# TensorE's steady steps as one loop, with q, k, x and the turned v held once and a new order of a step

## The chip, the cores and the metric

One Trainium2 chip, all 8 cores. Each core runs the same program on its own half of one of four images. The time is that of the slowest core, in microseconds (us) of device time, one launch.

## What is computed

```python
def attention(x, Wq, Wkv, Wo, bo, pos_emb):     # x already normalised
    x = jnp.roll(x, shift=(-4, -4), axis=(1, 2))
    x_inp = x.reshape(nw, 64, 64)               # nw windows of L=64 tokens, 64 channels
    q = x_inp @ Wq                              # 64 -> 8 heads of 64
    k, v = jnp.split(x_inp @ Wkv, 2, axis=-1)
    # q, k, v reshaped (not transposed) to nw, HEADS=8, L=64, DH=64
    sim = jnp.einsum('bhid,bhjd->bhij', q * DH ** -0.5, k) + pos_emb
    out = jnp.einsum('bhij,bhjd->bhid', softmax(sim), v)
    out = out.reshape(nw, 64, 512) @ Wo + bo
    return jnp.roll(out.reshape(b, h, w, c), shift=(4, 4), axis=(1, 2))
# result: x + attention(groupnorm(x, 32 groups)); x is (4, 192, 192, 64) float32
```

The reshape to heads mixes tokens and features: head h of a window holds tokens 8h to 8h+7, each with its 512 features as 8 rows of 64. So a "slice" s of 64 weight columns gives every eighth row of all heads.

## The kernel before

**Tiling.** A core has 24 steps. A step has three tiles (slots), a tile four windows: two sets (the two halves of the core's rows) by two windows. The 64 channels of each set fill half of the 128 partitions, so most products use quarters of the array: four 64x64 products run side by side (CORNERS).

**Stages.** First 18 loads feed the statistics of the group norm. Then, for each step, TensorE does: `project` of v (three tiles, 6 products of 512 f16 columns each, lines 730 to 737), `project` of q and k (L747; eight slices each for a *pair* of steps, 12 products of 384 columns a slice, so four slices of q and four of k a step), and for each tile `scores` (L782), `transposes` of the probabilities (L796, eight 128x128), `weigh` (L815) and, once a step, `output` (L832). Results land in a ring of four pairs of PSUM banks, used strictly in turn. x is split in a high and a low f16 part; each projection is three products.

**The other engines.** VectorE normalises x (L598), copies most of k out of PSUM (L623), adds the position table (L638), takes the row maxima (L647) and sums (L659), inverts (L665) and finishes the output (L678). GpSimd subtracts the maxima (L359), halves one of the two sums (L369), multiplies by the inverse (L378) and makes x's low part (L387). ScalarE reads q (L455), one k in four (L467), v (L479), takes the exponentials (L501), reads the transposed probabilities (L511) and the weighted values (L524), and makes x's high part (L438). v is turned from tokens to head rows by eight SBUF-to-SBUF DMAs a step from SP's queue (`turn_v`, L307), three in flight.

**Order.** Every engine's order is written out by hand, one body a step, unrolled over 24 steps and a last one that drains. Semaphores only count up; TensorE waits on ever higher values, which is why its 24 steps are 24 different pieces of code. x, q and k have two places (for the pair in use and the pair being made), the turned v two places, so that next to nothing is overwritten soon after its last use.

Of the kernel before, what the change touches and what calls it, by code (L numbers as in the profile page):

```python
# [32 lines left out]
P = 128  # L33
# [16 lines left out]
HALF = HEADS // 2  # L50
SET_TOK = TILES * L
SIDE = WIN * SET_TOK
PAIR_TILES = 2 * TILES
PAIR_TOK = 2 * SET_TOK
PAIR_SIDE = 2 * SIDE
PAIRS = 4
V_FLYING = 3
CORNERS = ((0, 0), (1, 1), (0, 1), (1, 0))
# [3 lines left out]
AHEAD = (("v", 0), ("v", 1), ("q", 0), ("k", 0), ("v", 2), ("q", 1), ("k", 1), ("k", 2), ("q", 2), ("q", 3), ("k", 3))  # L62
SLICES_A_STEP = SLICES // 2


def part_ahead(step, which, steps):

    kind, n = AHEAD[which]
    if kind == "v":
        return (kind, step + 1, n) if step + 1 < steps else None  # L70
    pair = step // 2 + 1
    return (kind, pair, n + SLICES_A_STEP * (step % 2)) if 2 * pair < steps else None

FIRST = tuple((kind, 0, n) for kind, n in AHEAD) + tuple((kind, 0, n + SLICES_A_STEP) for kind, n in AHEAD if kind != "v")


def ring_uses(steps):

    uses = list(FIRST)

    def parts(step, first, last):
        for which in range(first, last):
            use = part_ahead(step, which, steps)
            if use is not None:
                uses.append(use)

    def tile(kind, slot):
        if 0 <= slot < TILES * steps:  # L90
            uses.append((kind, slot))

    for step in range(steps + 1):
        slot = TILES * step
        parts(step, 0, 1)
        tile("s", slot)
        parts(step, 1, 2)
        tile("o", slot - 3)
        parts(step, 2, 3)
        tile("t", slot - 2)  # L100

        parts(step, 3, 4)
        tile("s", slot + 1)
        parts(step, 4, 5)
        tile("o", slot - 2)
        parts(step, 5, 6)
        tile("t", slot - 1)
        parts(step, 6, 8)

        tile("s", slot + 2)  # L110
        tile("o", slot - 1)
        parts(step, 8, 11)
        tile("t", slot)
        if step >= 1:
            uses.append(("out", step - 1))
    fills = itertools.accumulate(2 if use[0] == "t" else 1 for use in uses)
    return {use: number for number, use in enumerate(uses)}, dict(zip(uses, fills))


def build(nc, x_ch, x_pairs, x_out, wq, wkv, wo, bo, pos, out):  # L120
    STEPS = x_out.shape[0]
    PAIRS_OF_STEPS = STEPS // 2
# [9 lines left out]
    use_of, fills_of = ring_uses(STEPS)  # L132

    ctx = ExitStack()
    with ctx:
# [43 lines left out]
        e_sb = sb("e_sb", [P, 2, WIN, HEADS, L])  # L179
        avg = e_sb[:, 1, 1].rearrange("p h j -> p (h j)")[:, 0:P]  # L180
        e_half = sb("e_half", [P, HEADS, L // 2])
        probs = sb("probs", [P, 2, HEADS, WIN, L])
        row_max = sb("row_max", [P, WIN, HEADS])
        row_sum = sb("row_sum", [P, WIN, HEADS])
        row_inv = sb("row_inv", [P, 2, WIN, HEADS])

        pt_sb = sb("pt_sb", [P, HEADS, SETS * L])
# [28 lines left out]
        ring_filled = sem("ring_filled")  # L216
        ring_free = [sem(f"ring_free{i}") for i in range(PAIRS)]
        v_turned = [sem(f"v_turned{i}") for i in range(V_FLYING)]
        max_made = sem("max_made")
        sub_made = sem("sub_made")  # L220
        exp_made = sem("exp_made")
        half_made = sem("half_made")
        sum_made = sem("sum_made")
# [8 lines left out]
        def banks_of(use):  # L232
            return ring[use_of[use] % PAIRS]

        def free_of(use):
            return ring_free[use_of[use] % PAIRS]

        def wait_filled(eng, use, but=0):

            wait(eng, ring_filled, fills_of[use] - but)  # L240

        def wait_banks(eng, use):

            wait(eng, free_of(use), 2 * (use_of[use] // PAIRS))

        def wait_read(eng, use, banks=2):

            wait(eng, free_of(use), 2 * (use_of[use] // PAIRS) + banks)

        def wait_turned(eng, steps):  # L250

            for i, turned in enumerate(v_turned):
                wait(eng, turned, 16 * len(range(i, SLICES * steps, V_FLYING)))

        def of_pair(slot, half):
            return 2 * slot + half + 1
# [7 lines left out]
        def wait_x(eng, steps):  # L264

            wait(eng, x_first_made, min(steps, 2))
            wait(eng, x_made, steps - 2)

        def x_cols(step):

            return slice((step % 2) * SIDE, (step % 2 + 1) * SIDE)
# [14 lines left out]
        def _(sp):  # L286
# [43 lines left out]
            for step in range(STEPS):  # L330
# [4 lines left out]
                if step + 1 < STEPS:  # L335
                    turn_v(step + 1)
# [582 lines left out]
```

## Time and profile before

| | us |
|---|---|
| median of 3 runs | 532.09 (528.67 to 548.88) |
| the profiled execution, its own time | 534.58 |
| its span on the slowest core (core 2) | 532.8 |
| spans of the eight cores | 522.6 to 532.8 |

The profiled execution is 1.8 us longer than its slowest core's span and 2.5 us above the median of the runs. Every line below is of core 2. "Busy" is time in which an engine executes; the chain of waits runs back from the last instruction to what released each step of it, and "issue" in it is time for which the profile shows no releaser.

### The profile page before, as it was taken

How to read it: one execution, taken by the hardware profiler on the slowest of the kernel's cores; microseconds unless marked ns; L12 is line 12 of the kernel's file. 1: busy time of each engine (PE TensorE's matmuls, PEld its weight loads, DVE VectorE, ACT ScalarE, POOL GpSimd, SP SyncE). 2: the span in 40 equal slices, each digit the busy share in tenths (PEclk: the TensorE clock that was granted, in tenths of full speed). 3: DMA queues.
4: the chain of work that ended last, by engine and by line, in shares of the span. 5: the costliest groups of instructions: out<-in, count | busy, mean ns of one | idle time of the engine just before them, and what ended most of it. 6: DMA issues, size and time to landing. Idle time of an engine off the chain costs nothing.

```text
span 532.8 us, 31733 instructions; the slowest of 8 cores (522.6 to 532.8 us)
## 1 busy us (share of the span) xinstructions
PE 460.4 (86%) x14074; PEld 347.8 (65%) x14074; DVE 387.6 (73%) x767; ACT 406.3 (76%) x846; POOL 364.7 (68%) x389
## 2 busy tenths in 40 slices
PE   0008889999999899999999999999999999999885
PEld 0003557768777577677777777776777777767774
DVE  2785697867967677777977877776786787686761
ACT  0206779888898688888988898898887889778653
POOL 0002288778777768768877777877877877677882
PEclk9999999999999899999999999999999999999989
DMA  8994542453354252353443345245334325325510
GB/s 205 327 308 90 149 121 64 122 153 86 100 151 107 78 151 70 115 153 82 122 133 101 99 138 135 85 119 156 81 100 136 101 73 151 94 62 152 134 37 17
DMA packets 40713, 64.70 MB, mean 121 GB/s; under 512 B 5632, under 2 KB 36352, under 8 KB 40576
## 3 DMA queue, kind: packets, MB, share of 16 engines
q1 hardware_dynamic: 40256, 61.88, 41.4%
q8 instruction: 111, 1.82, 1.5%
q10 hardware_dynamic: 320, 0.79, 0.6%
q14 instruction: 26, 0.21, 0.1%
HBM read 20.19 MB, written 4.72 MB: 47 GB/s over the span
## 4 chain that ended last, share of the span: by engine, by line
PE 79%; DMA 5%; issue 5%; POOL 4%; ACT 3%; DVE 2%; POOLq 0%; SPq 0%; ACTq 0%; DVEq 0%
PE ring L747 18%; PE ring L815 14%; PE ring L796 13%; PE ring L782 13%; PE ring L832 12%; PE ring L736 10%; DMA k_sb<-x_ch 5%; POOL e_in L359 2%; DVE stats L574 1%; POOL probs L378 1%; ACT q_sb L455 1%; ACT v_tok L479 1%; POOL e_half L369 1%; PE ring L719 0%; ACT e_sb L501 0%
## 5 line engine op out<-in xcount | busy, mean ns | idle before, releaser
L359 POOL TENSOR_TENSOR e_in<-s_pos,row_max 128x512 f32<-128x512 f32 x144 | 148.4, 1046 | 43.1 <-DVE row_max L647 40.0
L378 POOL TENSOR_TENSOR probs<-e_sb,row_inv 128x512 f32<-128x512 f32 x144 | 147.4, 1046 | 0.8 <-DVE row_inv L665 0.8
L747 PE MATMUL ring<-x_hl,w_qkv 64*64 64x384 f16 x2304 | 120.3, 327 | 8.5 <-issue 6.9
L638 DVE TENSOR_TENSOR s_pos<-ring,pos_up 128x512 f32<-128x512 f32 x144 | 92.4, 683 | 24.0 <-PE ring L782 23.9
L524 ACT ACTIVATE o_sb<-ring 128x512 f32<-128x512 f32 x144 | 79.1, 609 | 39.2 <-PE ring L815 38.5
L479 ACT ACTIVATE v_tok<-ring 128x512 f32<-128x512 f32 x144 | 78.9, 608 | 26.8 <-PE ring L736 21.2
L501 ACT ACTIVATE e_sb<-e_in 128x512 f32<-128x512 f32 x144 | 92.3, 665 | 8.1 <-POOL e_in L359 8.1
L369 POOL TENSOR_TENSOR e_half<-e_sb 128x256 f32<-128x256 f32 x72 | 52.8, 733 | 65.2 <-ACT e_sb L501 65.0
L815 PEld LDWEIGHTS ring<-pt_sb,v_sb 64*64 64x64 f32 x4608 | 76.6, 135 | 29.6 <-issue 28.0
L815 PE MATMUL ring<-pt_sb,v_sb 64*64 64x64 f32 x4608 | 86.4, 221 | 8.7 <-issue 6.9
L647 DVE TENSOR_REDUCE row_max<-s_pos 128x8 f32<-128x512 f32 x144 | 93.2, 675 | 0.0
L623 DVE COPY k_sb<-ring 128x384 f32<-128x384 f32 x144 | 71.2, 550 | 29.8 <-PE ring L747 29.8
L782 PEld LDWEIGHTS ring<-k_sb,q_sb 64*64 64x64 f32 x4608 | 79.2, 136 | 17.2 <-issue 12.3
L747 PEld LDWEIGHTS ring<-x_hl,w_qkv 64*64 64x64 f16 x2304 | 62.3, 107 | 37.6 <-issue 18.1
L782 PE MATMUL ring<-k_sb,q_sb 64*64 64x64 f32 x4608 | 83.4, 221 | 3.0 <-issue 1.7
L455 ACT ACTIVATE q_sb<-ring 128x384 f32<-128x384 f32 x192 | 82.3, 515 | 4.3 <-PE ring L747 4.3
L796 PE MATMUL ring<-ident,probs 128*128 128x128 f32 x576 | 80.4, 283 | 5.4 <-POOL probs L378 4.3
L511 ACT ACTIVATE pt_sb<-ring 128x512 f32<-128x512 f32 x144 | 81.8, 650 | 2.0 <-PE ring L796 2.0
L796 PEld LDWEIGHTS ring<-ident,probs 128*128 128x128 f32 x576 | 62.7, 143 | 26.5 <-issue 19.9
L832 PE MATMUL ring<-o_sb,w_out 64*64 64x192 f32 x1536 | 68.2, 325 | 1.8 <-ACT o_sb L524 1.2
L832 PEld LDWEIGHTS ring<-o_sb,w_out 64*64 64x64 f32 x1536 | 59.0, 133 | 7.6 <-issue 4.7
L678 DVE SCALAR_TENSOR_TENSOR y_sb<-ring,bo_sb,res 128x192 f32<-128x192 f32 x48 | 17.8, 412 | 62.3 <-PE ring L832 62.3
(39 smaller groups left out, 281.8 us busy)
## 6 DMA issues: line engine op xcount, KB each, us to landing
v_sb<-v_tok SPq DMA_DIRECT2D x192, 192.0 KB
k_sb<-x_ch SPq DMA_DIRECT2D x18, 512.0 KB, 8.8
x_in<-x_pairs SPq DMA_DIRECT2D x12, 384.0 KB, 4.0
res<-x_out SPq DMA_DIRECT2D x24, 192.0 KB, 3.5
out<-y_sb SPq DMA_DIRECT2D x24, 192.0 KB, 3.7
k_sb<-wkv ACTq DMA_DIRECT2D x2, 256.0 KB, 10.7
k_sb<-wq ACTq DMA_DIRECT2D x2, 128.0 KB, 8.9
e_in<-pos SPq DMA_DIRECT2D x2, 128.0 KB, 9.0
```

The costliest lines, as they stand in the source:

```text
L359: pool.tensor_tensor(e_in[:, w], s_pos[:, w], row_max[:, w, :, None].broadcast_to([P, HEADS, L]), ALU.subtract).then_inc(sub_made, 1)
L378: pool.tensor_tensor(probs[:, par, :, w, :], e_sb[:, par, w], row_inv[:, par, w, :, None].broadcast_to([P, HEADS, L]), ALU.mult).then_inc( ...
L455: nc.scalar.activation(head_rows(q_sb, pair, st, s), tokens_of(banks_of(use)[st]), ACT.Copy).then_inc(free_of(use), 1)
L479: nc.scalar.activation(v_tok[:, step % 2, :, tile, st, :], banks_of(use)[st][:, :].rearrange("p (s d) -> p s d", d=DH), ACT.Copy, scale=1. ...
L501: nc.scalar.activation(e_sb[:, slot % 2, w], e_in[:, w], ACT.Exp, scale=1.0 / SIM_UP).then_inc(exp_made, 1)
L638: nc.vector.tensor_tensor(s_pos[:, w].rearrange("p h (t s) -> p h t s", s=SLICES), banks_of(use)[w][:, :].rearrange("p (h s t) -> p h t s" ...
L647: nc.vector.reduce_max(row_max[:, w], s_pos[:, w], AX.X).then_inc(max_made, 1)
L747: last = mm(banks_of(use)[st][w * DH:(w + 1) * DH, 0:PAIR_TOK], w_qkv[r, w_part, col:col + DH], x_hl[r, pair % 2, x_part].rearrange("p (a ...
L782: last = mm(banks_of(use)[w][st * L:(st + 1) * L, h * L:(h + 1) * L], q_sb[r, pair % 2, st, tile, h, :], k_sb[r, pair % 2, st, tile, h, :] ...
L796: last = nc.tensor.transpose(banks_of(use)[half][:, h * P:(h + 1) * P], probs[:, slot % 2, half * HALF + h].rearrange("p w j -> p (w j)"), ...
L815: last = mm(banks_of(use)[w][st * DH:(st + 1) * DH, h * L:(h + 1) * L], v_sb[r, step % 2, h, tile, st, :], pt_sb[r, h, st * L:(st + 1) * L ...
L832: last = mm(banks_of(use)[st][w * C:(w + 1) * C, 0:SET_TOK], w_out[r, s, :], o_sb[r, s, w].rearrange("p a h t -> p (a h t)"), start=s == 0 ...
```

## The change

TensorE's steps 2 to 22 become the body of one hardware loop of 21 rounds; steps 0, 1 and 23 to 25 stay unrolled (the drain is two steps long instead of one). So that each round is the same code, semaphores that TensorE waits on are taken down again after the wait (`take_banks`: wait for 2, subtract 2), and each use of a bank pair has a fixed pair (PLACES) in place of the strict turn. q, k, x and the turned v are held once. q and k are made per step: a `project` of q or k now covers two slices of one step, 24 products of 192 columns, where it was 12 of 384. v is turned in two chunks (tile 0, tiles 1 and 2), eight DMAs each. A transpose takes 64 partitions (one set) and yields 64 columns: 16 a tile instead of 8. v_tok, e_sb, row_inv and probs get a third place. The order of a step is new on all engines: `output` and two of the three `weigh` and `transposes` come a step later, all q and k projections lie in one run, and VectorE reads two of the three v tiles (it read none) and two k uses a step, ScalarE one v tile, four q and two k uses. Before the first step only step 0's q and k are projected, not a pair's.

```diff
-AHEAD = (("v", 0), ("v", 1), ("q", 0), ("k", 0), ("v", 2), ("q", 1), ("k", 1), ("k", 2), ("q", 2), ("q", 3), ("k", 3))
-SLICES_A_STEP = SLICES // 2
+AHEAD = (("q", 0), ("k", 0), ("v", 0), ("q", 1), ("k", 1), ("k", 2), ("q", 2), ("q", 3), ("k", 3), ("v", 1), ("v", 2))
+
+FIRST = (("v", 0, 0), ("v", 0, 1), ("q", 0, 0), ("k", 0, 0), ("v", 0, 2), ("q", 0, 1), ("k", 0, 1), ("q", 0, 2), ("k", 0, 2),
+         ("q", 0, 3), ("k", 0, 3))
+
+PLACES = (0, 3, 1, 2, 3, 0, 2, 1, 3, 0, 2, 3, 1, 0, 2, 3, 1, 0, 2, 3, 1)
...
-        x_in = sb("x_in", [P, XBUF, PAIR_SIDE])
-
-        x_hl = sb("x_hl", [P, 2, 2, PAIR_SIDE], F16)
-
-
-        q_sb = sb("q_sb", [P, 2, SETS, PAIR_TILES, HEADS, L])
-        k_sb = sb("k_sb", [P, 2, SETS, PAIR_TILES, HEADS, L])
-
-        v_tok = sb("v_tok", [P, 2, SLICES, TILES, SETS, DH])
-        v_sb = sb("v_sb", [P, 2, HEADS, TILES, SETS, DH])
-
-        stage_flat = k_sb[:, :, :, :, :, :].rearrange("p a b c h n -> p (a b c h n)")
-        stage = [stage_flat[:, i * CHUNK:(i + 1) * CHUNK] for i in range(STAGES)]
-        w_f = stage_flat[:, STAGES * CHUNK:STAGES * CHUNK + 3 * INNER]
+        x_in = sb("x_in", [P, XBUF, SIDE])
+
+        x_hl = sb("x_hl", [P, 2, SIDE], F16)
+
+
+        q_sb = sb("q_sb", [P, SETS, TILES, HEADS, L])
+        k_sb = sb("k_sb", [P, SETS, TILES, HEADS, L])
+
+        v_tok = sb("v_tok", [P, 3, SLICES, TILES, SETS, DH])
+        v_sb = sb("v_sb", [P, HEADS, TILES, SETS, DH])
...
+            def turn_v(step, chunk):
+
+                first, end = CHUNKS_OF_V[chunk]
+                for tile in range(first, end):
+                    wait_passed_on(sp, ("v", step, tile))
+                wait_filled(sp, ("o", TILES * (step - 1) + end - 1))
                 for s in range(SLICES):
-                    piece = SLICES * step + s
-                    turned = v_turned[piece % V_FLYING]
-                    wait(sp, turned, 16 * (piece // V_FLYING))
-                    sp.dma_start(v_sb[s:P:SLICES, step % 2].rearrange("p h a b d -> p h (a b d)"),
-                                 v_tok[:, step % 2, s].rearrange("p a b d -> p (a b d)")).then_inc(turned, 16)
+                    turned = v_turned[chunk][s % V_FLYING]
+                    wait(sp, turned, 16 * (s // V_FLYING))
+                    sp.dma_start(v_sb[s:P:SLICES, :, first:end].rearrange("p h a b d -> p h (a b d)"),
+                                 v_tok[:, step % 3, s, first:end].rearrange("p a b d -> p (a b d)")).then_inc(
+                                     turned, 16)
...
+            for step in range(1, STEPS + 2):
+                load_x(step + XBUF)
+                if step < STEPS:
+                    turn_v(step, 0)
+                if 2 <= step:
+                    if step - 2 < STEPS - 1:
+                        wait_passed_on(sp, ("out", step - 2))
+                    else:
+                        sp.wait_ge(y_last, SETS)
+                    store_y(step - 2)
+                    if step < STEPS:
+                        load_residual(step)
+                if step < STEPS:
+                    turn_v(step, 1)
...
+                read_o(slot - 4, 0)
+                read_o(slot - 4, 1)
                 exps(slot - 1, 0)
+                high_part(step + 1)
                 read_pt(slot - 3, 0)
                 read_pt(slot - 3, 1)
-                read_v(part(step, 0))
-                exps(slot - 1, 1)
-                read_v(part(step, 1))
-                read_o(slot - 3)
-                read_q(part(step, 2))
-
+                exps(slot, 1)
+
+                exps(slot, 0)
+                read_o(slot - 3, 0)
+                read_o(slot - 3, 1)
+                read_pt(slot - 2, 1)
                 read_pt(slot - 2, 0)
-                read_pt(slot - 2, 1)
-                exps(slot, 0)
-                exps(slot, 1)
-                high_part(step + 4)
-                read_v(part(step, 4))
-                read_o(slot - 2)
-                read_q(part(step, 5))
-
+                read_q(part(step, 0))
+                read_k(part(step, 1))
+                exps(slot + 1, 1)
+                read_q(part(step, 3))
+                read_k(part(step, 5))
+                read_q(part(step, 6))
+
+                read_q(part(step, 7))
+                exps(slot + 1, 0)
+                read_o(slot - 2, 1)
+                read_o(slot - 2, 0)
+                read_pt(slot - 1, 1)
                 read_pt(slot - 1, 0)
-                read_pt(slot - 1, 1)
-                exps(slot + 1, 0)
-                read_o(slot - 1)
-                exps(slot + 1, 1)
-                read_q(part(step, 8))
-                read_q(part(step, 9))
-                read_k(part(step, 10))
+                exps(slot + 2, 1)
+                read_v(part(step, 9))
...
+            def release_scores(slot):
+
+                if not is_slot(slot):
+                    return
+                for made in add_made:
+                    dve.wait_ge(made, slot + 1)
+                dve.sem_inc(free_of(("s", slot)), 2)
...
+                add_positions(slot, 1)
                 add_positions(slot, 0)
-                add_positions(slot, 1)
+                maxima(slot, 1)
+                release_scores(slot)
+                sums(slot - 1, 1)
                 maxima(slot, 0)
                 sums(slot - 1, 0)
-                maxima(slot, 1)
-                sums(slot - 1, 1)
                 inverses(slot - 1)
 
-                read_k(part(step, 3))
+                add_positions(slot + 1, 1)
                 add_positions(slot + 1, 0)
-                add_positions(slot + 1, 1)
+                maxima(slot + 1, 1)
+                release_scores(slot + 1)
+                maxima(slot + 1, 0)
+                finish(step - 2)
                 sums(slot, 0)
-                maxima(slot + 1, 0)
-                maxima(slot + 1, 1)
                 sums(slot, 1)
                 inverses(slot)
-                read_k(part(step, 6))
-
-                read_k(part(step, 7))
+
                 add_positions(slot + 2, 0)
                 add_positions(slot + 2, 1)
+                read_v(part(step, 2))
+                release_scores(slot + 2)
+                read_k(part(step, 4))
+                maxima(slot + 2, 1)
+                maxima(slot + 2, 0)
+                read_k(part(step, 8))
+                sums(slot + 1, 1)
                 sums(slot + 1, 0)
-                maxima(slot + 2, 0)
-                maxima(slot + 2, 1)
-                sums(slot + 1, 1)
+                normalise(step + 2)
                 inverses(slot + 1)
-                finish(step - 1)
+                read_v(part(step, 10))
...
+            def take_banks(use):
+
+                if use in taken_over:
+                    pe.wait_ge(free_of(use), 2)
+                    pe.sem_inc(free_of(use), -2)
...
+                for s in (2 * n, 2 * n + 1):
+                    col = (INNER if kind == "k" else 0) + s * DH
+                    for i, (x_part, w_part) in enumerate(PARTS):
+                        for st, w in CORNERS:
+                            r = slice(st * C, (st + 1) * C)
+                            of_slice = banks_of(use)[st][w * DH:(w + 1) * DH, 0:2 * SET_TOK].rearrange(
+                                "p (a s n) -> p s a n", s=2, n=L)[:, s % 2]
+                            last = mm(of_slice, w_qkv[r, w_part, col:col + DH],
+                                      x_hl[r, x_part].rearrange("p (a w n) -> p w a n", w=WIN, n=L)[:, w],
+                                      start=i == 0, stop=i == len(PARTS) - 1)
...
-                for half in range(2):
-                    for h in range(HALF):
-                        last = nc.tensor.transpose(banks_of(use)[half][:, h * P:(h + 1) * P],
-                                                   probs[:, slot % 2, half * HALF + h].rearrange("p w j -> p (w j)"),
-                                                   ident[:, :])
-                    last.then_inc(ring_filled, 1)
+                pe.wait_ge(norm_made, WIN)
+                pe.sem_inc(norm_made, -WIN)
+                take_banks(use)
+                for h in range(HEADS):
+                    for st in range(SETS):
+                        r = slice(st * L, (st + 1) * L)
+                        last = nc.tensor.transpose(banks_of(use)[st][:, h * L:(h + 1) * L],
+                                                   probs[r, slot % TILES, h].rearrange("p w j -> p (w j)"), ident[r, r])
+                last.then_inc(ring_filled, 1)
...
+            def work(step):
                 slot = TILES * step
+                scores(slot)
+                weigh(slot - 4)
+                transposes(slot - 3)
+
+                scores(slot + 1)
+                output(step - 2)
+                weigh(slot - 3)
+                transposes(slot - 2)
+
+                scores(slot + 2)
                 project(part(step, 0))
-                scores(slot)
                 project(part(step, 1))
-                weigh(slot - 3)
                 project(part(step, 2))
-                transposes(slot - 2)
-
                 project(part(step, 3))
-                scores(slot + 1)
                 project(part(step, 4))
-                weigh(slot - 2)
                 project(part(step, 5))
-                transposes(slot - 1)
                 project(part(step, 6))
                 project(part(step, 7))
-
-                scores(slot + 2)
-                weigh(slot - 1)
                 project(part(step, 8))
+                weigh(slot - 2)
                 project(part(step, 9))
+                transposes(slot - 1)
                 project(part(step, 10))
-                transposes(slot)
-                output(step - 1)
+
+            pe.wait_ge(out_loaded, OUT_LOADS * 16)
+            for step in range(FULL):
+                work(step)
+            with nc.Fori(0, STEPS - 1 - FULL, 1, engines=(mybir.EngineType.PE,), head_slot={mybir.EngineType.PE: 0}):
+                work(FULL)
+            for step in range(STEPS - 1, STEPS + LAG):
```

## Rows read from the trace of the kernel before

**Rows 1.** The page: busy time, share of the span, instructions of each engine.
```profile
PE 460.4 (86%) x14074; PEld 347.8 (65%) x14074; DVE 387.6 (73%) x767; ACT 406.3 (76%) x846; POOL 364.7 (68%) x389
```

**Rows 2.** The steady stretch of 20 steps as one window: busy time of each engine, clock.
```profile
core 2: us, PE busy (x) PEld busy (x) DVE busy (x) ACT busy (x) POOL busy (x), PEclk, DMA share, GB/s
93.40:481.10 387.70, 373.85 (x11660) 284.07 (x11657) 298.09 (x597) 328.92 (x693) 299.16 (x317) 1.00 0.41 113
```

**Rows 3.** The chain of waits over one steady step: start, length, what.
```profile
248.27 2.83 PE ring L832 x64
251.10 0.75 PE ring L736 x6
251.85 1.09 PE ring L782 x64
252.94 0.76 PE ring L736 x6
253.70 1.09 PE ring L815 x64
254.79 0.49 PE ring L747 x12
255.27 1.02 PE ring L796 x8
256.30 0.61 PE ring L747 x12
256.91 0.93 PE ring L782 x64
...
263.23 0.93 PE ring L815 x64
264.16 0.97 PE ring L747 x23
265.13 0.47 issue
...
267.44 2.76 PE ring L832 x64
```

**Rows 4.** The page: the queue that fetches instructions, packets and bytes.
```profile
q8 instruction: 111, 1.82, 1.5%
```

**Rows 5.** The same queue in 77.5:88.7 and then in 172:186.
```profile
q8 instruction: 4, 0.07, 2.3%
...
q8 instruction: 3, 0.05, 1.7%
```

**Rows 6.** TensorE's products in order, around its longest stop.
```profile
177.24 1.16 PE L815 MATMUL ring<-pt_sb,v_sb 64*64 64x64 f32 x64
178.22 0.32 PE L747 MATMUL ring<-x_hl,w_qkv 64*64 64x384 f16 x1
181.02 1.17 PE L747 MATMUL ring<-x_hl,w_qkv 64*64 64x384 f16 x11 [2.48 <-issue]
```

**Rows 7.** Groups of the steady stretch 93.4:481: busy, mean ns | idle before, releasers.
```profile
L747 PE MATMUL ring<-x_hl,w_qkv 64*64 64x384 f16 x1920 | 101.8, 327 | 6.9 <-issue 6.9
L638 DVE TENSOR_TENSOR s_pos<-ring,pos_up 128x512 f32<-128x512 f32 x120 | 77.0, 683 | 14.5 <-PE ring L782 14.5
L815 PE MATMUL ring<-pt_sb,v_sb 64*64 64x64 f32 x3840 | 71.8, 221 | 6.1 <-issue 6.1
L455 ACT ACTIVATE q_sb<-ring 128x384 f32<-128x384 f32 x159 | 68.3, 514 | 3.8 <-PE ring L747 3.8
L479 ACT ACTIVATE v_tok<-ring 128x512 f32<-128x512 f32 x120 | 65.7, 607 | 23.4 <-PE ring L736 19.1 <-DMA v_sb<-v_tok 4.3
L623 DVE COPY k_sb<-ring 128x384 f32<-128x384 f32 x120 | 59.4, 551 | 23.3 <-PE ring L747 23.3
```

**Rows 8.** SP's issues in order over one step: start, length, count.
```profile
264.26 7.79 SPq L307 DMA_DIRECT2D v_sb<-v_tok  x8
272.10 1.68 SPq L295 DMA_DIRECT2D out<-y_sb  x1
273.82 0.43 SPq L291 DMA_DIRECT2D res<-x_out  x1
```

**Rows 9.** The chain from the first projections to the first scores.
```profile
49.28 0.82 ACT x_hl L438 x2
50.11 0.77 ACT q_sb L455 x2
...
52.63 1.64 ACT q_sb L455 x4
54.27 0.77 ACT k_sb L467 x2
55.03 0.78 ACT q_sb L455 x2
...
57.08 1.64 ACT q_sb L455 x4
58.71 0.78 ACT k_sb L467 x2
59.49 0.25 issue
59.73 1.20 PE ring L782 x64
```

More of the change, by code:

```diff
@@ L120, in build, with part, out @@
-def build(nc, x_ch, x_pairs, x_out, wq, wkv, wo, bo, pos, out):
+    return (kind, step + 1, n) if step + 1 < steps else None
+def ring_uses(steps):
+    def part(step, which):
+        return part_ahead(step, which, steps)
+    def tile(kind, slot):
+        return (kind, slot) if 0 <= slot < TILES * steps else None
+    def out(step):
+        return ("out", step) if 0 <= step < steps else None
+    order = [(use, (n + 1) % PAIRS) for n, use in enumerate(FIRST)]
+    for step in range(steps + LAG):
+        slot = TILES * step
+        row = (
+                tile("s", slot), tile("o", slot - 4), tile("t", slot - 3), tile("s", slot + 1), out(step - 2),
+                tile("o", slot - 3), tile("t", slot - 2), tile("s", slot + 2), part(step, 0), part(step, 1),
+                part(step, 2), part(step, 3), part(step, 4), part(step, 5), part(step, 6), part(step, 7),
+                part(step, 8), tile("o", slot - 2), part(step, 9), tile("t", slot - 1), part(step, 10),
+        )
+        order += [(use, pair) for use, pair in zip(row, PLACES) if use is not None]
+    number = {use: n for n, (use, _) in enumerate(order)}
+    after, latest = {}, {}
+    for use, pair in order:
+        if pair in latest:
+            after[latest[pair]] = use
+        latest[pair] = use
+    return number, dict(order), after
@@ L232, in banks_of, with wait_filled, wait_passed_on @@
         def banks_of(use):
-            return ring[use_of[use] % PAIRS]
+            return ring[pair_of[use]]
         def free_of(use):
[L236 to L256, printed above, removed]
+            return ring_free[pair_of[use]]
+        def wait_filled(eng, *uses):
+            wait(eng, ring_filled, max((use_of[use] + 1 for use in uses if use in use_of), default=0))
+        def wait_passed_on(eng, *uses):
+            wait_filled(eng, *(after[use] for use in uses))
         def is_slot(slot):
@@ L519, in read_o @@
                 use = ("o", slot)
-                wait_filled(act, use)
-                if tile == 0 and step >= 1:
-                    wait_filled(act, ("out", step - 1))
-                for w in range(WIN):
-                    nc.scalar.activation(o_sb[:, :, w, tile].rearrange("p s h t -> p h s t"),
-                                         banks_of(use)[w][:, :].rearrange("p (h s t) -> p h s t", h=HEADS, s=SLICES),
-                                         ACT.Copy).then_inc(free_of(use), 1)
@@ L676, in finish @@
                 wait(dve, y_stored[par], 16 * (step // 2))
+                made = free_of(use) if step < STEPS - 1 else y_last
                 for st in range(SETS):
@@ L870, in by_channel, with by_step @@
     return half.reshape(-1, C).T
[L873 removed]
+def by_step(half):
     windows = by_window(half)
[L876 to L878 removed]
+    steps = windows.shape[1]
+    return np.ascontiguousarray(windows.transpose(1, 0, 6, 2, 3, 5, 4).reshape(steps, P, SIDE))
 def by_output(half):
```

392 lines of the change are left out of this document (156 added, 236 removed).

## Prediction

> **What bounds the kernel now.** I read the page's first line, then the steady stretch as one window, then the chain of waits inside it. The page has TensorE busy longest, 460.4 us [rows 1]. From the end of step 1 (93.4) to that of step 21 (481.1) lie 20 steps, 387.7/20 = 19.39 us a step; in them TensorE is busy 373.85, that is 18.69 a step, ScalarE 16.45, GpSimd 14.96, VectorE 14.90, at the full clock of 2.4 GHz [rows 2]. The chain of a steady step is TensorE from one `output` to the next, with a single other piece, 0.47 of "issue" [rows 3]. So a step lasts as long as TensorE's work and its own stops. Adding the pieces of such a step without that stop gives 18.29 us: output 2.76; v 3 x 0.75; scores 1.09, 0.93, 0.93; weigh 1.09, 1.09, 0.93; q and k 5.2 in all; transposes 3 x 1.02 [rows 3]. The other 1.1 us of 19.39 are stops and their edges. The stops that the groups name are "issue": 6.9 us ahead of L747 and 6.1 ahead of L815 in 20 steps, 0.65 a step [rows 7].
>
> **What "issue" is.** The instruction queue moved 111 packets, 1.82 MB, for 28,148 loads and products [rows 1, 4]: 16.4 KB or about 256 instructions a packet, and 128 products with their loads. Scores and a weigh together are such a block, and TensorE eats it in 0.93 + 0.93 = 1.86 us [rows 3]. Four packets come within 11.2 us where it is hurried, three intervals, so one in at most 3.7 us; in the 14 us around the longest stop there are only three [rows 5], and the products stop for 2.48 us in the middle of a q slice, with nothing else to wait for [rows 6]. So TensorE is at times starved of instructions.
>
> **TensorE's work in a step of the new kernel.**
> - *Array shape.* After a product of another shape the next group is longer: scores 1.09 after v against 0.93, a q slice 0.61 after transposes against 0.49 [rows 3], 0.12 to 0.16. Ahead of the transposes there is a cost too: eight of 128 columns take 1.02; output's 16 groups of four, 192 columns each, take 2.76, so 128 columns take 0.115 and eight 0.92, which leaves 0.10. One excursion out of the 64x64 shape and back costs 0.25. Before there are six a step (three v, three transposes). After, transposes have 64 rows and 128 columns like v, and v, transposes, v stand in a row, so four: -0.5.
> - *Transposes.* 64 f32 columns in a group side by side last 0.93/16 = 0.058 (scores, rows 3). A tile now has 16 products of 64 columns. If the two sets run side by side: 8 x 0.058 = 0.47; if one after the other: 0.93, no gain on 0.92. The v products are the nearest row, of the same shape and with the same two sets: six of 512 columns in 0.75, where 512 columns at 2.4 GHz last 0.213 and six in a row would be 1.28. They run in pairs. I take 0.47: 3 x -0.45 = -1.35. The upper bound is 0.
> - *q and k.* Columns stay the same, groups double: 3 of 384 columns in 0.49 (0.163 each, columns 0.160) become 6 of 192 at 0.083. That is +0.01 to 0.02 a use, with output's excess of 0.0125 a group +0.07. I take +0.02 x 8 = +0.15.
> - *Waits.* Each use of the ring has a wait and a subtraction; many stand together ahead of the first scores and two of the weighs. No row shows subtractions. Same-shape neighbours, which have waits now, lose nothing (0.93 after 0.93, rows 3); a place with many waits shows 0.25 of issue [rows 9]. Bounds 0 to 3 x 0.25; I take 0.3. The jump back is in this too.
>
> Sum 18.29 - 0.5 - 1.35 + 0.15 + 0.3 = 16.9 us.
>
> **The others.** VectorE gets four reads of v and loses two of k. A k read of 384 is 59.4/120 = 0.495; a PSUM read of 512 is nearest to the position add, 77.0/120 = 0.64 [rows 7]. 14.90 + 2.57 - 0.99 = 16.5. ScalarE loses four v reads (65.7/120 = 0.55) and gets two more of 384 (68.3/159 = 0.43) [rows 7]: 16.45 - 2.2 + 0.9 = 15.1. GpSimd stays at 15.0. SP issues 16 turning DMAs a step instead of eight. Eight with three in flight take 7.79, the store 1.68, the residual 0.43 [rows 8]. At that pace 2 x 7.79 + 2.1 + the load of x, priced as the residual, 0.4 = 18.1. But a piece now carries one or two thirds of the bytes, and the first two issues in such a row go out as fast as SP can make them; at 0.53 each (what of 7.79 is issue can't be seen in the row, so I use half) it is 10 to 11. I take SP as just inside. Its cover: chunk 1 may start when the third weigh is done, some 2 us into a step, and is wanted at some 14; chunk 0 has longer.
>
> The two copies that become one bring waits: the reads of new q and k may start only after this step's third scores, and the next scores only after the last read. In a step of 17 us the third scores end near 9, then nine uses in 5 us; ScalarE has 12 reads and an exponential there, 12 x 0.43 + 0.64 = 5.8, VectorE v0, k1, k3 and the adds, 2 x 0.64 + 4 x 0.495 + 1.3 = 4.6 with two maxima between. The weigh, two v and a transpose behind them (0.93 + 0.75 + 0.47 + 0.75) cover what is left. It fits, without much room.
>
> **The step and the sum.** TensorE 16.9, VectorE 16.5. Of today's 1.1 of stops the fetch's 0.65 goes if the loop's code stays on the chip, 0.45 stays, and two engines near their limit in turn cost more than one; I estimate 0.35. That gives 17.7, 1.7 less than 19.39. Steps 1 to 21 gain 21 x 1.7 = 35.7. At the start the chain of reads from 49.28 to 59.49 loses 8 q reads (0.41 each), four k reads (1.55) and 0.82 of x [rows 9]: 5.7; VectorE's eight k reads run beside it. Bounds 3 to 6. Behind: step 22 has q and k now and costs 2.9 more than today's, step 23 3.5 less, and the drain is a chain through GpSimd that keeps its length: 0. From the profiled execution's 534.6: 534.6 - 35.7 - 5.7 = 493; it stood 2.5 above the median, so 491 on the median's scale.
>
> **Rivals.**
> - *The loop fetches again, slower.* A step has 1,412 loads and products and some 50 waits, 5.7 blocks. Place: the jump back. If a round finds its code gone, each step needs 5.7 packets at up to 3.7 us [rows 5] = 21.1, and a stop at the jump like those seen, 1 to 2.5 [rows 6]. That decides as soon as the fetches of a step exceed 19.4. 21 x (1.7 to 3.5) with the start's gain: 560 to 600, likeliest 595. For it: the queue of before is never seen far ahead, as a stop of 2.48 shows; more code than now is wanted per us. Against: nothing in the trace jumps back, so no row bears on it, and the misses seen are all of code that runs for the first time.
> - *A cover breaks, T near 18.5.* SP at the present pace gives 18.1; or transposes gain nothing, since each now loads 128 columns for 64 that stream: PE 18.25 and T 18.8. Eight transposes in 0.92 load 128 columns and stream 128, so the row cannot tell which of the two sets the pace. 21 x 0.6 to 0.9 less: 507 to 514.
> - *No change.* Readers of PSUM late in the long run of q and k give back all: T of 19.1 and more, 521 to 540.
>
> By the Trainium skill (Runtime: NRT & Kernel Launch, Instruction fetch mechanics) a taken branch whose target is outside the present two pages forces a fetch before anything goes on, which would be the first rival and some 595. The same section gives TensorE room for 2048 instructions, by which a body of 1,460 stays and the forecast holds. No row here shows either. By the skill's TensorE: Matmul & The Clock Gate, LDWEIGHTS (loading the stationary operand), a load of 128 columns lasts 128/1.2 = 107 ns; eight in turn would be 0.86, and the step near 18.8.
>
> **Chances.** Forecast (474 to 500) 0.56; a broken cover (500 to 521) 0.21; no change (521 to 543) 0.09; fetching again 0.14. The lower end has both bounds at their best: T 16.9, 21 x 0.8 less than the forecast. With 474 to 524 about two in ten are outside. 2% is about what a measurement here can tell from no change. Faster by over 2% 0.77, same 0.09, slower 0.14.
>
> **What would show it.** Right: some 35 packets of the instruction queue instead of 111; no "issue" ahead of q and weigh inside rounds 3 to 22; transposes of a tile in 0.5 to 0.6; first scores near 54; 17.7 from output to output, TensorE and VectorE both above 90% busy. Wrong: packets at 5 or 6 a step and a stop once a round (first rival); transposes at 0.9, or `weigh` waiting for the turning DMA (second); TensorE waiting for ScalarE or VectorE reads in the q and k run (third).

## Result and profile after

The changed kernel takes 500.45 us (median of 4, 499.71 to 502.46) beside 531.19 for the kernel before on the same chip: a ratio of 0.9442 (0.9391 to 0.9493), 30.7 us less. The forecast was 491, in a range of 474 to 524. In some executions half of the chip is granted a lower clock and the time is longer; the ratios of this document, with their 95% intervals, leave those out, the medians do not. The profiled execution has a span of 498.6 us on its slowest core, against 532.8 before.

The page of the changed kernel: busy time of each engine, and the queue that fetches instructions.
```profile
PE 425.6 (85%) x16954; PEld 364.8 (73%) x16954; DVE 418.8 (84%) x814; ACT 378.2 (76%) x798; POOL 365.7 (73%) x390
...
q8 instruction: 23, 0.38, 0.3%
```
There are 2,880 more products than in [rows 1], TensorE is busy 35 us less, and 111 packets of instructions [rows 4] have become 23. In 117:450, some 20 rounds, the view of the queues has no line of this one at all: every packet belongs to code that runs for the first time, and the jump back asks for none.

Nineteen steady steps as one window, beside [rows 2]:
```profile
core 2: us, PE busy (x) PEld busy (x) DVE busy (x) ACT busy (x) POOL busy (x), PEclk, DMA share, GB/s
117.32:439.51 322.19, 322.19 (x13418) 279.96 (x13414) 309.60 (x609) 293.10 (x629) 288.55 (x305) 1.00 0.47 128
```
A step is 322.19/19 = 16.96 us. TensorE is shown busy for all of it. VectorE has 16.3 a step, ScalarE 15.4, GpSimd 15.2. Here are pieces of such a step in TensorE's order (start, length, line, what; compare [rows 3]):
```profile
252.34 0.71 PE L778 MATMUL ring<-ident,probs 64*128 64x64 f32 x16
252.98 1.16 PE L763 MATMUL ring<-k_sb,q_sb 64*64 64x64 f32 x64
...
259.24 1.19 PE L728 MATMUL ring<-x_hl,w_qkv 64*64 64x192 f16 x48
260.36 0.82 PE L714 MATMUL ring<-w_qkv,x_hl 64*128 64x512 f16 x6
261.11 3.23 PE L728 MATMUL ring<-x_hl,w_qkv 64*64 64x192 f16 x144
264.29 1.16 PE L799 MATMUL ring<-pt_sb,v_sb 64*64 64x64 f32 x64
...
266.04 0.65 PE L778 MATMUL ring<-ident,probs 64*128 64x64 f32 x16
266.53 0.81 PE L714 MATMUL ring<-w_qkv,x_hl 64*128 64x512 f16 x6
```
From start to start a transpose takes 0.64 where the array's shape changes behind it and 0.49 between two v; two q and k uses take 1.12, six 3.18. No line of this step ends in a wait.

**Where the 34.2 us of span went** (core 2 of both kernels, by the starts of scores in TensorE's order). These are, of the changed kernel, the first scores, those of step 3, and those of the last tile:
```profile
54.05 2.04 PE L763 MATMUL ring<-k_sb,q_sb 64*64 64x64 f32 x122 [1.44 <-PEq L701]
...
114.65 1.16 PE L763 MATMUL ring<-k_sb,q_sb 64*64 64x64 f32 x64
...
463.16 1.16 PE L763 MATMUL ring<-k_sb,q_sb 64*64 64x64 f32 x64
```
And of the kernel before, the last two of these (its first scores are in [rows 9]):
```profile
113.44 1.16 PE L782 MATMUL ring<-k_sb,q_sb 64*64 64x64 f32 x64
...
509.79 1.99 PE L782 MATMUL ring<-k_sb,q_sb 64*64 64x64 f32 x64
```
- To the first scores: 59.73 to 54.05, -5.7.
- From there to step 3: 53.71 to 60.60, +6.9 (the ramp).
- From there to the last tile's scores: 396.35 to 348.51, -47.8.
- From there to the end: 23.0 to 35.4, +12.4 (the drain).

The steady part gained more than was forecast, and both ends gave some of it back.

The ramp in TensorE's order, the changed kernel's step 2, which is the loop's first round:
```profile
101.76 0.62 PE L763 MATMUL ring<-k_sb,q_sb 64*64 64x64 f32 x25
103.73 0.81 PE L763 MATMUL ring<-k_sb,q_sb 64*64 64x64 f32 x39 [1.35 <-issue]
...
110.44 0.45 PE L799 MATMUL ring<-pt_sb,v_sb 64*64 64x64 f32 x12
111.80 1.03 PE L799 MATMUL ring<-pt_sb,v_sb 64*64 64x64 f32 x52 [0.91 <-issue]
```
It stops in the middle of operations, at 25 of the 64 products of a `scores` and at 12 of the 64 of a `weigh`, as in [rows 6]; this is code that runs for the first time. The instruction queue in the ramp, 54.05:114.65 of the changed kernel and then 59.73:113.44 of the kernel before:
```profile
q8 instruction: 14, 0.23, 1.7%
...
q8 instruction: 12, 0.20, 1.6%
```
That is 60.60/14 = 4.33 us a packet and 53.71/12 = 4.48.

The drain in TensorE's and SP's order:
```profile
466.58 2.10 PE L799 MATMUL ring<-pt_sb,v_sb 64*64 64x64 f32 x64 [2.25 <-PEq L701]
...
473.10 7.90 SPq L284 DMA_DIRECT2D v_sb<-v_tok  x8
...
476.85 1.14 PE L799 MATMUL ring<-pt_sb,v_sb 64*64 64x64 f32 x64
...
483.23 1.99 PE L799 MATMUL ring<-pt_sb,v_sb 64*64 64x64 f32 x64 [4.60 <-PEq L701]
...
490.76 4.66 PE L814 MATMUL ring<-o_sb,w_out 64*64 64x192 f32 x64 [1.24 <-issue]
```
Its windows:
```profile
465.00:475.00 10.00, 6.94 (x180) 6.28 (x184) 3.81 (x9) 5.36 (x11) 7.05 (x8) 0.66 0.37 103
475.00:485.00 10.00, 5.40 (x196) 5.23 (x188) 1.43 (x4) 2.69 (x6) 2.04 (x2) 0.79 0.36 94
485.00:499.00 14.00, 7.90 (x153) 6.61 (x147) 0.74 (x2) 3.21 (x6) 0.00 (x0) 0.62 0.09 30
```
SP begins the last step's chunk 1 of v only when the third weigh of the step before has let go of `v_sb`, and has eight DMAs in 7.9 us to issue. In a steady step the run of q and k covers that; the last step projects nothing for a next one. TensorE waits 4.6 us for them. In the windows it is little busy and its granted clock is between 0.62 and 0.79, where it was 1.00 in the steady part, so partly 1.2 GHz. It falls for the first time ahead of that wait: the weigh at 466.58, behind a wait of 2.25, lasts 2.10 instead of 1.11. The one at 476.85 is back at 1.14; behind the 4.6 a weigh lasts 1.99, and output 4.66 instead of 2.78. In the kernel before, the clock of the last 13 us was 0.98, and that of the 10 us ahead of them 0.89. The new order also leaves more work behind the last scores: five weighs and four tiles of transposes, where the kernel before has four and three.

### The profile page after: what moved, and what is told of

Read it like the earlier page. It is cut to its first block and busy times, and to the rows that moved or that the text cites. A ratio compares the mean times of both kernels' runs of the same rounds, so it can differ in the third digit from the quotient of the medians.

```text
span 498.6 us, 38223 instructions; the slowest of 8 cores (493.2 to 498.6 us)
## 1 busy us (share of the span) xinstructions
PE 425.6 (85%) x16954; PEld 364.8 (73%) x16954; DVE 418.8 (84%) x814; ACT 378.2 (76%) x798; POOL 365.7 (73%) x390
## 5 line engine op out<-in xcount | busy, mean ns | idle before, releaser
L728 PE MATMUL ring<-x_hl,w_qkv 64*64 64x192 f16 x4608 | 107.6, 244 | 6.3 <-issue 4.0
L728 PEld LDWEIGHTS ring<-x_hl,w_qkv 64*64 64x64 f16 x4608 | 95.6, 107 | 19.8 <-issue 18.4
L799 PEld LDWEIGHTS ring<-pt_sb,v_sb 64*64 64x64 f32 x4608 | 80.8, 139 | 16.6 <-issue 13.4
L763 PEld LDWEIGHTS ring<-k_sb,q_sb 64*64 64x64 f32 x4608 | 75.0, 136 | 19.4 <-issue 16.2
L462 ACT ACTIVATE pt_sb<-ring 128x512 f32<-128x512 f32 x144 | 78.4, 603 | 2.5 <-PE ring L778 2.3
L576 DVE TENSOR_SCALAR v_tok<-ring 128x512 f32<-128x512 f32 x92 | 59.2, 685 | 13.8 <-PE ring L714 12.5
L714 PE MATMUL ring<-w_qkv,x_hl 64*128 64x512 f16 x432 | 60.0, 385 | 0.5 <-PEq L701 0.5
L559 DVE COPY k_sb<-ring 128x384 f32<-128x384 f32 x100 | 50.6, 548 | 8.7 <-PE ring L728 8.6
L778 PE MATMUL ring<-ident,probs 64*128 64x64 f32 x1152 | 51.5, 231 | 2.4 <-PEq L701 2.3
L778 PEld LDWEIGHTS ring<-ident,probs 64*128 64x128 f32 x1152 | 44.6, 142 | 10.3 <-issue 2.6
```

The costliest lines, as they stand in the source:

```text
L728: last = mm(of_slice, w_qkv[r, w_part, col:col + DH], x_hl[r, x_part].rearrange("p (a w n) -> p w a n", w=WIN, n=L)[:, w], start=i == 0, s ...
L763: last = mm(banks_of(use)[w][st * L:(st + 1) * L, h * L:(h + 1) * L], q_sb[r, st, tile, h, :], k_sb[r, st, tile, h, :], start=True, stop=True)
L778: last = nc.tensor.transpose(banks_of(use)[st][:, h * L:(h + 1) * L], probs[r, slot % TILES, h].rearrange("p w j -> p (w j)"), ident[r, r])
L799: last = mm(banks_of(use)[w][st * DH:(st + 1) * DH, h * L:(h + 1) * L], v_sb[r, h, tile, st, :], pt_sb[r, st, h, :], start=True, stop=True)
```

## Experiments

All are timed beside the kernel before on the same chip.

**The same order, written out.**
```diff
-            with nc.Fori(0, STEPS - 1 - FULL, 1, engines=(mybir.EngineType.PE,), head_slot={mybir.EngineType.PE: 0}):
-                work(FULL)
+            for step in range(FULL, STEPS - 1):
+                work(step)
```


> The changed kernel with its 21 loop rounds written out; every engine's order, buffers and waits stay. Theory (the loop's gain is that its code is fetched once): 5.7 instruction packets a step are fetched again, at 3.4 to 3.7 us each, so a step lasts 19.5 to 21 us instead of 16.96, the instruction queue moves about 135 packets instead of 23, and the kernel takes 555 to 590 us, slower than the kernel of before. Rival (fetching is hidden and the gain is that of shapes and order): a step within 0.3 us of 16.96, 500 to 508 us.

638.34 us (636.1 to 640.0), ratio 1.1996 (1.1907 to 1.2086). Twenty steps on core 0 as one window, the queue's row, and a piece of TensorE's order:
```profile
120.42:596.07 475.65, 370.58 (x14136) 309.55 (x14132) 331.69 (x637) 312.27 (x659) 304.24 (x320) 1.00 0.36 94
...
q8 instruction: 113, 1.85, 1.8%
...
317.51 0.94 PE L728 MATMUL ring<-x_hl,w_qkv 64*64 64x192 f16 x36 [1.48 <-issue]
```
23.78 us a step, with 113 packets in 475.65 us: 4.21 us a packet. The theory is right in kind, and the rival is out. But step and time lie above the 19.5 to 21 and 555 to 590 that were expected, since a packet takes 4.21 and not 3.4 to 3.7. It made me read the kernel before the same way. Its queue in the window of [rows 2]:
```profile
q8 instruction: 91, 1.49, 1.7%
```
387.70/91 = 4.26 us a packet. So it looks as if the kernel before, with TensorE 96% busy, already went at the pace of its instructions. The next two runs bear this out.

**Transposes of whole tiles in the changed kernel.**
```diff
-                for h in range(HEADS):
-                    for st in range(SETS):
-                        ... nc.tensor.transpose(banks_of(use)[st][:, h * L:(h + 1) * L], probs[r, ..., h], ident[r, r])
+                for half in range(2):
+                    for h in range(HEADS // 2):
+                        ... nc.tensor.transpose(banks_of(use)[half][:, h * P:(h + 1) * P], probs[:, ...], ident[:, :])
```


> The changed kernel with the 8 transposes of 128x128 per tile of before in place of 16 of 64 rows. Theory (two transposes of 64 rows run side by side, and the shape is that of v, so three of the changes of shape go too): a tile's transposes rise from 0.65 to about 1.05 us, the ones between the two v tiles from 0.49 to 1.1; TensorE's step 16.96 + 0.4 + 0.4 + 0.6 = 18.3 to 18.5, 21 steps of it +28 to +32 us, 528 to 533 us. Rival (a transpose is paced by its 128 loaded columns, the gain lies elsewhere): step within 0.5 us of 16.96, 500 to 511 us.

528.43 us, ratio 0.9916 (0.9884 to 0.9948): within 2% of the kernel before, and as the theory expected. TensorE's order on core 1:
```profile
259.85 0.82 PE L715 MATMUL ring<-w_qkv,x_hl 64*128 64x512 f16 x6
260.61 1.09 PE L778 MATMUL ring<-ident,probs 128*128 128x128 f32 x8
261.63 0.82 PE L715 MATMUL ring<-w_qkv,x_hl 64*128 64x512 f16 x6
```
A step is 18.36 (output at 266.41, then at 284.77), also as expected, so the transposes by sets with their saved shape changes are worth 18.36 - 16.96 = 1.40, and the rest of 19.39 - 16.96 = 2.43, that is 1.03, is there without them. TensorE is again busy all the time: next to nothing is left of the 1.1 of stops of before. The transposes are those of before here, so it is not shorter transposes that ended these stops. Nor is it the new order alone, which has stops again when it is written out: it is the loop.

**Transposes by sets in the kernel before, alone.**
```diff
+                for h in range(HEADS):
+                    for st in range(SETS):
+                        ... nc.tensor.transpose(banks_of(use)[st][:, h * L:(h + 1) * L], probs[r, slot % 2, h], ident[r, r])
-                wait_filled(act, use, 1 - half)
+                wait_filled(act, use)
```


> The kernel of before with nothing changed but the transposes, now 16 a tile of 64 rows. Theory: TensorE's work falls by 3 x 0.38 = 1.1 us a step, 24 x 1.1 = 27 us, but 48 more loads and products a step are fetched and some of it comes back as stops for instructions; 507 to 518 us. Rival (fetch takes all of it, since the stops sit where the products are short): 525 to 533 us, with more issue time ahead of the products than the 13 us of before.

545.8 us (541.3 to 550.8) beside 533.01 (527.73 at the lowest): no gain at all, and more likely a loss; no ratio was taken. The time lies outside both ranges: the rival's stops for instructions came, and its 525 to 533 was too low still. The edit has a second effect: ScalarE reads a tile only when all 16 transposes are done, and a weigh waits for both reads. TensorE's groups, its waits in 95:490, a window of 19 steps and the queue in it, all of core 4:
```profile
L796 PE MATMUL ring<-ident,probs 64*128 64x64 f32 x960 | 44.4, 231 | 3.4 <-issue 3.4
...
PE ring L814 <- issue: 15.3, 18, 3.0
...
PE ring L831 <- ACT q_sb L455: 5.4, 12, 0.5
...
110.18:489.97 379.79, 345.48 (x11591) 263.54 (x11591) 284.50 (x569) 315.42 (x664) 286.39 (x303) 0.99 0.40 110
...
q8 instruction: 91, 1.49, 1.8%
```
The transposes did get shorter, and TensorE is busy 18.18 a step instead of 18.69, but the step is 19.99. It has 48 more loads and products, 91 packets for 19 steps where there were 91 for 20, and 379.79/91 = 4.17 us a packet. What the transposes saved came back as "issue": 30.2 us in the four largest groups of waits, where the kernel before has 13.0 in two [rows 7]. Another 0.3 us a step is a wait for ScalarE's reads of q, 5.4 us in all, so not the whole loss is the fetch's.

**Two steps a round.**
```diff
-            with nc.Fori(0, STEPS - 1 - FULL, 1, ...):
+            with nc.Fori(0, (STEPS - 1 - FULL) // 2, 1, ...):
                 work(FULL)
+                work(FULL)
```
(and step 22 written out)

> The changed kernel with two steps in a round: 10 rounds of two steps, step 22 written out. The body has 11.5 packets of 256 instructions instead of 5.7. Theory (a round is quick because all its code is still there from the round before, which needs room for it; the body of one step fits): two steps don't fit, each round fetches its 11 or 12 packets, the queue moves some 130 to 140 packets, a step lasts 20 to 24 us, the kernel 560 to 640 us. Rival (the loop itself keeps the fetch ahead, whatever its length): about 30 packets, 499 to 504 us.

670.54 us (669.48 to 675.94), ratio 1.2654 (1.2599 to 1.2709). The queue's row, and output in TensorE's order on core 0:
```profile
q8 instruction: 142, 2.33, 1.6%
...
303.13 2.95 PE L814 MATMUL ring<-o_sb,w_out 64*64 64x192 f32 x63
...
326.61 2.77 PE L814 MATMUL ring<-o_sb,w_out 64*64 64x192 f32 x62
...
354.30 3.23 PE L814 MATMUL ring<-o_sb,w_out 64*64 64x192 f32 x63
```
A body of 2 x 5.7 packets is fetched anew each round: 23.5 us for the step without the jump, as in the written-out kernel, and 27.7 for the one with it. The theory holds, with a step and a time above its 20 to 24 and 560 to 640. So a round with its jump costs some 4 us more than two steps without one where the target is gone, and a jump costs nothing where the body is 5.7 packets. Not all of the 4 need be the jump's own: the round shown moves 12 packets and not 11.4, which is 2.5 us at 4.2 a packet, and the granted clock is 0.88 in its second step. By the Trainium skill (Runtime: NRT & Kernel Launch, Instruction fetch mechanics) TensorE has room for 2048 instructions. By that a body of some 1,460 stays and one of 2,920 doesn't, with which both kernels agree. The same section has a taken branch to a target outside the present two pages force a fetch; the changed kernel jumps back over 5.7 pages without one, so the measurement decides against it.

**A third step written out.**
```diff
-FULL = 2
+FULL = 3
```


> The changed kernel with one more step written out ahead of the loop (steps 0 to 2, the loop is steps 3 to 22, 20 rounds). Theory (the ramp loses 6.9 us against the kernel of before because steps 0, 1 and the first round fetch their code; a step that fetches lasts 23.1 where a resident one lasts 16.96): one more such step, +6 to +7 us, 506 to 508 us, 28 or 29 instruction packets, and the step from the third to the fourth output about 23 us. Rival (the ramp is long because of the softmax chain and empty stages, not of fetching): +0 to +1 us, 500 to 502 us.

555.59 us beside 550.4 for the kernel before, instead of 506 to 508: on that chip TensorE's granted clock lay at 0.85 to 0.91 on all cores, and for the kernel before at 0.89 to 0.95 on half of them, so the ramp can't be read from it. Once more on another chip, beside the changed kernel itself:

> The same kernel as in the run before, with steps 0 to 2 written out, since in that run TensorE was granted 0.85 of its clock on half of the chip in every execution, that of the kernel before too. Theory (a step that fetches its code lasts some 23 us where a resident one lasts 16.96): +6 to +7 us on the changed kernel run beside it, 28 or 29 instruction packets. Rival (the ramp is the softmax chain's, not the fetch's): +0 to +1 us.

> The changed kernel once more, on the same chip as the runs beside it, to compare with them. 499 to 503 us where the kernel before takes 530 to 533; step 16.96.

506.31 us (ratio 0.9541, 0.947 to 0.9613) and 498.41 (0.9392, 0.9324 to 0.946): 7.9 us for one step more outside the loop, a little over the 6 to 7 of the theory and far from the rival's 0 to 1. Its page has 29 packets, 6 more; output in TensorE's order on core 6:
```profile
96.19 3.43 PE L814 MATMUL ring<-o_sb,w_out 64*64 64x192 f32 x64
...
120.71 3.23 PE L814 MATMUL ring<-o_sb,w_out 64*64 64x192 f32 x63
...
141.58 2.78 PE L814 MATMUL ring<-o_sb,w_out 64*64 64x192 f32 x64
158.54 2.78 PE L814 MATMUL ring<-o_sb,w_out 64*64 64x192 f32 x64
```
24.5, 20.9, then 16.96 from the first round that repeats. From output to output, code that runs for the first time costs 4 to 7.5 us more than its repeats. The same cost is in the ramp, whose +6.9 goes with its two packets more than before, 14 and not 12; that the fetch is all of the 6.9 was not measured by itself.

**The last step's v in a place of its own** (no wait for the weigh of the step before, both chunks turned ahead of the store).
```diff
-                wait_filled(sp, ("o", TILES * (step - 1) + end - 1))
+                if step < STEPS - 1:
+                    wait_filled(sp, ("o", TILES * (step - 1) + end - 1))
+                place = v_last if step == STEPS - 1 else v_sb
```


> The changed kernel with the last step's turned v in a place of its own (so its DMAs wait for no weigh), issued ahead of the store. Theory (the drain is 12 us longer than that of before because the one place of the turned v exposes the turn, 4.6 us, and TensorE, waiting, falls to half its clock): the wait of 4.6 us ahead of the weigh of the last step's second tile goes, and 5 to 10 us of the time, 490 to 496 us. Rival (the drain is the softmax chain's own): no change beyond 1 us.

498.69 us, ratio 0.9383 (0.9324 to 0.9443). On core 4:
```profile
462.47 16.66 SPq L288 DMA_DIRECT2D stage_all<-v_tok  x16
...
481.41 1.99 PE L806 MATMUL ring<-pt_sb,stage_all 64*64 64x64 f32 x64 [3.81 <-PEq L707]
```
The time missed its 490 to 496 and is that of the changed kernel within 2 us. The wait only shrank, from 4.60 to 3.81: with three transfers in flight SP issues one in 16.66/16 = 1.04 us. So eight in flight in that step:

> As the run with the last step's turned v in a place of its own, but the last step's eight DMAs of a chunk may all be in flight, not three. There the last of 24 turning DMAs landed at 481, 1.04 us each, and TensorE waited 3.8 us for it at half its clock after. Theory (in the drain SP's pace sets the end): issues of 0.6 us each end near 472, the wait goes, and with it the half clock in the last weighs and output: 488 to 494 us. Rival (the DMAs' own rate or the softmax of the last tile sets the end): 496 to 499 us.

494.51 us, ratio 0.932 (0.9285 to 0.9356). On core 2:
```profile
461.22 13.00 SPq L289 DMA_DIRECT2D stage_all<-v_tok  x16
...
481.88 1.16 PE L807 MATMUL ring<-pt_sb,stage_all 64*64 64x64 f32 x64 [1.27 <-PEq L708]
484.28 4.36 PE L822 MATMUL ring<-o_sb,w_out 64*64 64x192 f32 x64 [1.24 <-issue]
```
The weighs are back at full clock, output on this core isn't. 494.51 is just above the 488 to 494 expected and under both kernels; again, beside the changed kernel on one chip:

> The kernel with the last step's turned v in its own place and eight DMAs in flight once more, beside the changed kernel. Theory (the drain's exposed turn and the half clock that follows cost 6 us): 5 to 7 us below the changed kernel of the same chip. Rival (the gain was the chip's): within 2 us of it.

493.88 us (0.9314, 0.9246 to 0.9382), 4.5 less than the changed kernel's 498.41. The expected 5 to 7 was a little too much; the rival's 2 at most is ruled out. The last scores and the last output on its slowest core, core 4, with a span of 491.2:
```profile
463.35 1.16 PE L770 MATMUL ring<-k_sb,q_sb 64*64 64x64 f32 x64
...
485.14 2.83 PE L822 MATMUL ring<-o_sb,w_out 64*64 64x192 f32 x64 [1.24 <-issue]
```
Here output is at full clock too, as on all cores but one, and the drain lasts 491.2 - 463.35 = 27.9 us, where it was 35.4 in the changed kernel (34.4 on this chip) and 23.0 before.

**Two of the three parts of a projection** (leaves out the product of the high part of x with the low part of the weights).
```diff
-PARTS = ((0, 0), (1, 0), (0, 1))
+PARTS = ((0, 0), (1, 0))
```


> The changed kernel with two products in each projection instead of three: the product of x's high part with the weights' low part is left out. TensorE's work in a step falls by 8 x 0.17 (q and k) + 3 x 0.21 (v) = 2.0 us, to 14.9 to 15.0; VectorE has 16.3 us of work a step, ScalarE 15.4, GpSimd 15.2. Theory (TensorE alone sets the step, the others have the slack their busy times show): the step falls until VectorE sets it, 16.3 to 16.5 us, the kernel 488 to 491 us. Rival (the order ties ScalarE and GpSimd in as well): no shorter than 16.8 us a step, 496 to 500 us.

495.14 us, ratio 0.9303 (0.9263 to 0.9343). A window on core 3:
```profile
150.00:400.00 250.00, 238.93 (x9692) 202.40 (x9686) 244.08 (x489) 229.99 (x502) 230.19 (x245) 1.00 0.48 133
```
From output at 248.37 to that at 264.77 are 16.40 us, as expected, with VectorE at 244.08/250 = 98%. So VectorE is 0.56 us behind TensorE in the changed kernel and bounds next. The kernel's time missed its 488 to 491, with 491.22 at the lowest. In the profiled execution, of 503.16, the two slowest cores ran at a mean clock of 0.90 and 0.91; the other six had spans of 484.9 to 490.2.

## Why the prediction was right, and where it was wrong

- **TensorE's work of 16.9: right** (16.96). The pieces hold too: transposes in pairs, 0.49 to 0.64 a tile (0.5 to 0.6 forecast), q and k 0.53 a use (0.51). The sum hides two terms that were off: transposes and shapes together gave 1.40 and not 1.35 + 0.5, and q and k with their waits cost less than 0.15 + 0.3, since with whole transposes the step is 18.36 beside the 18.29 of clean work before. By the Trainium skill (TensorE: Matmul & The Clock Gate, LDWEIGHTS (loading the stationary operand)) a load of 128 columns would last 107 ns, and eight pairs, by an estimate from that, 0.86; 0.49 speaks against that here.
- **VectorE, ScalarE, GpSimd: right** within 0.3 (16.3, 15.4, 15.2 against 16.5, 15.1, 15.0). SP's 16 issues take 5.91 + 5.45 = 11.4 us in a step, and with the store, the residual and the load of x 13.0, more than the 10 to 11 but inside the step; in the steady part no cover broke.
- **The start: right.** 5.7 forecast, 5.7 measured.
- **"0.45 of the stops stays", and 0.35 for coupling: wrong.** Both are nothing: T is 16.96 and not 17.7. I had given to the fetch only the idle time that the groups call "issue", 0.65 of 1.1. The window divided by its packets gives 4.55 packets at 4.26 a step. The two written-out variants go at 4.21 and 4.17, whatever their work, and with the loop in and the transposes as before, 1.03 of the 1.1 goes: all of 19.39 was the fetch's pace. It also explains why the transposes alone gave nothing: the expectation of 507 to 518 made the same mistake once more.
- **"From step 1 on each step gains 1.7", and the end priced at 0: wrong.** Steps that run their code once are at 20 to 24.5, since the new order has 5.7 packets where the old had 4.55: +6.9 in the ramp. The drain cost +12.4. I had called it a chain through GpSimd that keeps its length; much of it is a turn of v whose cover, q and k of a next step, is absent in the last step, and TensorE's clock. A place of its own and more in flight give back 4.5 of the time; on the profiled core, with the clock full to the end, the drain is 27.9. What the 4.8 left above the 23.0 of before is made of wasn't separated: the weigh and the tile of transposes more behind the last scores, the later output and the code written out for the last steps are candidates.
- **The refetching rival (0.14): did not come**: no packet from 117 to 450 us. It was real with twice the body. The price per packet, at most 3.7 from one hurried stretch, was too low for a sustained rate: 4.2. By the prediction's own terms (21.1 and up to 2.5 for the jump) its upper end would have been some 615, not 600. The page has 23 packets in all; the 35 of the forecast came with no working.
- **The cover of v, second rival (0.21): it broke in one place.** The measured 500.45 lies just above the forecast's band of 474 to 500, so in this rival's band. Its steps of 18.5 did not come; its sign, `weigh` waiting for the turning DMA, did, once, in the drain.
- **A slip in the working.** "q and k 5.2 in all" doesn't fit: with it the pieces add up to 19.33. The sum of 18.29 takes 4.16, which is near what the lines of [rows 3] give without the stop's edge. The forecast was built on 18.29 and isn't touched.

The two errors have opposite signs. By the places above, the steady part was to give 35.7 and gave 47.8, 12.1 more; the ends were to cost nothing and cost 6.9 + 12.4 = 19.3. With the start as forecast, 7.2 us are left between the forecast's 41.4 and the 34.2 of the spans; the time is in the range partly by luck, because they offset each other. Most of the rest up to the 9.5 between 491 and 500.45 is the 2.5 by which the profiled execution of before stood above its median: that of the changed kernel (500.48) stands at it.

## What to carry to other kernels

Divide a long steady window by the packets of TensorE's instruction queue: if a packet comes to some 4.2 us, as in three kernels here, suspect that the step is bound by its number of instructions, even with TensorE shown 96% busy. Then cheaper products buy nothing until there are fewer of them or they stay on the chip in a loop. A loop body that stays turns the whole stop into gain, one of twice the size loses more than the written-out code; and what stands outside the loop pays the fetch still, so write out as few steps as possible. Price the first and last steps separately: what covers a DMA in each step is missing in the last.

## What the runs showed of the hardware

- TensorE's instructions came at one packet of some 256 in 4.17 to 4.26 us over 380 to 476 us, in three kernels with different work (61 loads and products a us or fewer). A short stretch was faster: 7 packets in the 24.5 us from 96.19 in the kernel with three steps written out. A loop body of 5.7 packets repeated from 117 to 450 us without a packet; one of 11.4 moved 12 a round, and the round lasted some 4 us more than two steps without a jump.
- Transposes of 64 rows and 64 columns with 128 columns loaded ran two side by side: 16 in 0.49 us, 0.061 a pair.
- A DMA that turns v is issued in 0.71 us in the steady step shown (11.4/16), in 1.04 in the last (three in flight) and 0.81 with eight.
